# A masked attention and FFN kernel: V laid out in SBUF at a step of 272 words (high part) and 256 words (low part) instead of 258

## What was changed

Each tile of the high part starts 272 words after the one ahead of it instead of 258, each tile of the low part 256 words instead of 258. A word has 4 bytes, so the steps were 1032 bytes and are 1088 and 1024 bytes, both multiples of 64. What is read and written of each tile stays the same (258 and 256 columns). `v_hi` becomes 364 words longer in each partition and `v_lo` 52 words shorter, so all buffers declared behind them move.

```diff
     VW = D + 2
+    VS = D + 16
...
-        v_hi = sb("v_hi", [P, TILES * VW], F32R)
-        v_lo = sb("v_lo", [P, TILES * VW], F32R)
+        v_hi = sb("v_hi", [P, TILES * VS], F32R)
+        v_lo = sb("v_lo", [P, TILES * D], F32R)
...
-                        pe.matmul(attn_ps[t][:, 0:VW], hi, v_tiles[0][:, m], start=(m == 0), stop=False)
-                        pe.matmul(attn_ps[t][:, 0:D], hi, v_tiles[1][:, m, 0:D], start=False, stop=False)
-                        mm = pe.matmul(attn_ps[t][:, 0:VW], lo, v_tiles[0][:, m], start=False, stop=(m == TILES - 1))
+                        pe.matmul(attn_ps[t][:, 0:VW], hi, v_tiles[0][:, m, 0:VW], start=(m == 0), stop=False)
+                        pe.matmul(attn_ps[t][:, 0:D], hi, v_tiles[1][:, m], start=False, stop=False)
+                        mm = pe.matmul(attn_ps[t][:, 0:VW], lo, v_tiles[0][:, m, 0:VW], start=False, stop=(m == TILES - 1))
...
-                lo(v_tiles[1][:, 2 * u:2 * u + 2, 0:D], v_ps[u % 2].rearrange("p (t d) -> p t d", t=2),
+                lo(v_tiles[1][:, 2 * u:2 * u + 2], v_ps[u % 2].rearrange("p (t d) -> p t d", t=2),
                    v_tiles[0][:, 2 * u:2 * u + 2, 0:D]).then_inc(v_split, 1)
```

## The program it belongs to

```python
def gnn(xn, adj):                     # xn = layernorm(x)
    q, k, v = xn @ Wq.T, xn @ Wk.T, xn @ Wv.T
    mask = adj.T
    scores = where(mask, q @ k.T, -1e30)
    attn = where(mask, softmax(scores, axis=1), 0.0)
    return attn @ v
x = x + gnn(layernorm(x), adj)
# then: router softmax, top 2 of 64, capacity 256 per expert, one shared FFN
# h = gelu(xn @ w1.T + b1); y = h @ w2.T + b2; out = x + y * gate
```

## The kernel as it stood

| | |
|---|---|
| time, median of 3 runs | 735.26 us (732.03 to 735.71) |
| profiled execution | 735.74 us, span 734.0 us |
| mean granted clock of TensorE | 0.993 |
| busy: PE, DVE, ACT, POOL | 97%, 68%, 56%, 43% of the span |
| chain that ended last, share of PE | 87% |
| value matmuls L556, L557, L558, 676 each | mean 291, 283, 283 ns |
| score matmuls L478, L479, L480, 780 each | mean 279, 278, 278 ns |
| second FFN product, 208 of each line | mean 286, 285, 284 ns |

### Profiler output for the unedited kernel

How to read it: one execution, slowest core, us unless ns; L and a number is a source line. 1 busy time by engine, 2 the same in 40 slices (tenths; PEclk the granted TensorE clock), 3 DMA queues, 4 the chain that set the end, 5 groups by cost and what they waited for, 6 DMA issues and landing times.

```text
span 734.0 us, 15337 instructions
## 1 busy us (share of the span) xinstructions
PE 708.3 (97%) x5962; PEld 702.6 (96%) x5962; DVE 495.9 (68%) x932; ACT 408.9 (56%) x774; POOL 315.3 (43%) x333
## 2 busy tenths in 40 slices
PE   4999999999999999999999999999978999999996
PEld 3999999999999999999999999999977999999996
DVE  4688666676767878777878777788847456365443
ACT  4653656565565646565655656465647665555442
POOL 5442556464555646464645546464657600000000
PEclk9999999999999999999999999999989999999999
DMA  9101010202020110102020201100055431212200
GB/s 293 55 2 63 1 48 30 77 29 77 16 90 17 55 50 24 69 29 77 30 77 15 91 15 52 55 26 32 18 157 161 132 127 44 87 62 70 87 29 29
DMA packets 28152, 45.81 MB, mean 62 GB/s; under 512 B 3504, under 2 KB 16432, under 8 KB 28080
## 3 DMA queue, kind: packets, MB, share of 16 engines
q1 hardware_dynamic: 27264, 44.25, 18.2%
q10 hardware_dynamic: 816, 0.59, 0.3%
HBM read 31.20 MB, written 13.63 MB: 61 GB/s over the span
## 4 chain that ended last, share of the span: by engine, by line
PE 87%; issue 4%; DVE 3%; POOL 3%; ACT 2%; DMA 1%; SPq 0%; DVEq 0%; POOLq 0%; ACTq 0%
PE score_ps L478 11%; PE score_ps L480 11%; PE score_ps L479 11%; PE attn_ps L556 10%; PE attn_ps L558 10%; PE attn_ps L557 10%; PE attn_ps L478 4%; PE attn_ps L479 4%; PE attn_ps L480 4%; POOL pT_lo L432 1%; PE max_ps L535 1%; DMA ring<-in_x 1%; PE q_ps L480 1%; PE q_ps L479 1%; PE q_ps L478 1%
## 5 line engine op out<-in xcount | busy, mean ns | idle before, releaser
L432 POOL TENSOR_TENSOR pT_lo<-ring,pT_hi 128x512 fp32r<-128x512 f32 x169 | 219.2, 1298 | 229.7 <-ACT ring L776 229.0
L775 ACT ACTIVATE pT_hi<-ring 128x512 fp32r<-128x512 f32 x169 | 106.2, 628 | 202.2 <-DVE ring L968 121.9
L478 PE MATMUL score_ps<-qT_hi,xnT_hi 128*128 128x256 f32 x780 | 217.9, 279 | 0.0
L479 PE MATMUL score_ps<-qT_lo,xnT_hi 128*128 128x256 f32 x780 | 216.8, 278 | 0.0
L480 PE MATMUL score_ps<-qT_hi,xnT_lo 128*128 128x256 f32 x780 | 216.7, 278 | 0.0
L556 PE MATMUL attn_ps<-v_hi,pT_hi 128*128 128x258 f32 x676 | 197.0, 291 | 7.4 <-POOL pT_lo L432 5.8
L557 PE MATMUL attn_ps<-v_lo,pT_hi 128*128 128x256 f32 x676 | 191.3, 283 | 0.0
L558 PE MATMUL attn_ps<-v_hi,pT_lo 128*128 128x258 f32 x676 | 191.2, 283 | 0.0
L903 DVE TENSOR_TENSOR ring<-score_ps,no_edge 128x512 f32<-128x512 f32 x169 | 116.5, 689 | 108.7 <-PE score_ps L480 92.8
L478 PEld LDWEIGHTS score_ps<-qT_hi,xnT_hi 128*128 128x128 f32 x780 | 147.0, 188 | 0.0
L479 PEld LDWEIGHTS score_ps<-qT_lo,xnT_hi 128*128 128x128 f32 x780 | 146.7, 188 | 0.0
(11 more groups left out here) (145 smaller groups left out, 1066.6 us busy)
## 6 DMA issues: line engine op xcount, KB each, us to landing
edges_sb<-in_edges SPq DMA_DIRECT2D x13, 832.0 KB, 4.5
x<-in_x SPq DMA_DIRECT2D x13, 256.0 KB, 2.7
x_out<-x SPq DMA_DIRECT2D x13, 256.0 KB, 2.0
xhatT_out<-rT_hi SPq DMA_DIRECT2D x13, 256.0 KB, 2.1
xhatT_out<-rT_lo SPq DMA_DIRECT2D x13, 256.0 KB, 2.3
qT_hi<-xhatT_out SPq DMA_DIRECT2D x13, 256.0 KB, 2.8
qT_lo<-xhatT_out SPq DMA_DIRECT2D x13, 256.0 KB, 3.0
ring<-x_out SPq DMA_DIRECT2D x13, 256.0 KB, 3.0
```

The source lines that it names most:

```text
L432: g.tensor_tensor(pT_lo[:, h % 3], slot(h), pT_hi[:, h % 3], ALU.subtract).then_inc(probs_split, 1)
L478: pe.matmul(out_ps, lhs[0], rhs[0], start=start, stop=False)
L479: pe.matmul(out_ps, lhs[0], rhs[1], start=False, stop=False)
L775: a.activation(pT_hi[:, h % 3], slot(h), ACT.Exp).then_inc(exp_hi_out, 1)
```

## Timing with the edit

Change in run time: +1.2%.

The kernel with the change takes 742.75 us (median of 6 runs, 741.59 to 745.32) against 734.24 us for the kernel before in the same comparison: ratio 1.0119, 95% interval 1.0104 to 1.0134. It is slower by about 8.5 us. The profiled execution has a span of 741.2 us at a mean granted clock of 0.997; the one of the kernel before had 734.0 us at 0.993, so the clock was, if anything, on the side of the change.

The account below looks back on a forecast made before the run. The prediction took TensorE to bound the kernel where the change acts; faster reading of V would save 2 to 5 us over 2028 value matmuls, taken as 2.5 us, from 735.3 to 732.8 us, range 725.5 to 737.5 us.

Parts of the forecast that it names:

- TensorE bounds the attention, so its rate goes one for one into the time: Between 300 and 400 us TensorE is always busy at full clock; a shorter value product shortens steps almost one for one.
- Aligned rows of V would gain 1 to 2.5 ns a value matmul, about 2.5 us: Value products: aligned V rows gain about 1 to 2.5 ns each, over 2028 matmuls 2 to 5 us, taken as 2.5.
- Two units at other offsets take the same 1.45 us, so the step of 258 words may matter little: Value products of units 1 and 4: different V offsets, both 1.45 us, so the 258-word step's share is doubtful.
- The sum took the reading of V as the only term that counts: Value products: the change can alter only how fast TensorE reads V; 2.5 us taken, ceiling 14 us.
- the contrary case: V rows in phase with weight loads, or moved buffers contended: 1.5 ns a value product, 3 us; slower by over 0.5%: 0.10.

## Afterwards

### Why the prediction was wrong

The cause of the outcome is the move of the buffers behind V, not the layout of V. The change makes the two V buffers longer in each partition, and the query buffers and all others behind them start 1216 bytes later, while the buffers of the normalised x (the xn buffers, which hold the FFN's weights later on), declared ahead of V, stay. With V untouched and only that move made, the kernel took 744.99 us against 734.32 us (+1.43%, interval 1.26 to 1.6); with V in its new layout and the later buffers shifted by 64 bytes more, it took 732.87 us (-0.13%, interval -0.32 to +0.05). What slows down is each matmul that reads one operand from the xn buffers and the other from a moved buffer: a score matmul starts every 119.2 ns instead of 115.0, a query matmul every 118.3 instead of 113.3, one of the first FFN product every 118.5 instead of 113.8.

**TensorE bounds the attention, so its rate goes one for one into the time: right.** Busy time stayed 100% of 300 to 400 us at full granted clock while the matmuls started there fell from 861 to 849. From the first value matmul of block 0 to the first of block 12 the profiled run needed 489.3 us instead of 483.1. The rates account for it: 1824 scores x 4.2 ns = 7.7 us and 120 query matmuls x 5.0 ns = 0.6 us, less 1872 values x 0.8 ns = 1.5 us, is 6.8 us beside the 6.2 measured. The two FFN products would add 624 x 4.7 ns = 2.9 us and 624 x 1.1 ns = 0.7 us, but from their first matmul to their last they took only 1.7 us longer (153.8 us instead of 152.2). Most of what is missing is the clock: the kernel before ran 17 matmuls of the second FFN product at the lower of TensorE's two clock levels (1.2 and not 2.4 GHz), 213 ns apart instead of 118, which cost it 1.6 us, and the changed kernel ran none there. Ahead of the first value matmul the slower rate cost nothing (64.4 us before, 64.0 after).

```profile
723.60:727.10 3.50, 3.50 (x18) 3.50 (x18) 0.26 (x1) 0.00 (x0) 0.00 (x0) 0.51 0.24 80
```

This is the kernel before: us, then PE, PEld, DVE, ACT, POOL; clock 0.51, DMA share, GB/s.

**Aligned rows of V would gain 1 to 2.5 ns a value matmul, about 2.5 us: not met in the kernel as changed.** Averaged over all value matmuls that follow one another without a wait, with starts to the nanosecond, the distance was 120.0 ns before and 119.7 after, 0.7 us over 2028 matmuls. With the later buffers 64 bytes further it was 118.8 ns, a gain of 1.3 ns or 2.6 us, which is what was forecast. But with V untouched and the later buffers moved it was 119.8 ns, so at that place of the probabilities the new layout of V was worth next to nothing. The two times do not give it a value either: 1.0119 for the whole change and 1.0143 for the move alone have overlapping intervals, and at equal granted clock (0.997) single executions took 743.01 and 742.91 us.

**"Two units at other offsets take the same 1.45 us, so the step of 258 words may matter little": a misreading.** Read to 0.01 us, twelve matmuls cannot show a difference under 0.8 ns, and two units are not enough. In the trace of the kernel before, the value matmuls of unit 0 start 117.7 ns apart, those of units 1 and 2 120.2, those of units 4 and 6 121.1, in groups without a wait and the same within 0.6 ns in each block; the kernel with all buffers 64 bytes later repeats these figures. After the change all units lie between 119.1 and 119.9 ns. Units 0 and 6 before:

```profile
311.70 0.28 PE L556 MATMUL attn_ps<-v_hi,pT_hi 128*128 128x258 f32 x1
...
313.12 0.28 PE L478 MATMUL score_ps<-qT_hi,xnT_hi 128*128 128x256 f32 x1
...
329.04 0.28 PE L556 MATMUL attn_ps<-v_hi,pT_hi 128*128 128x258 f32 x1
...
330.49 0.28 PE L478 MATMUL score_ps<-qT_hi,xnT_hi 128*128 128x256 f32 x1
```

These are 1.42 and 1.45 us. Between the units only the tiles of V change their place modulo 256 bytes, by 16 bytes from one unit to the next, so the rows of V do count; the new layout replaced quick and slow units by units of one rate, instead of making all of them quick.

**The sum took the reading of V as the only term that counts: the step that failed.** The prediction saw that every buffer behind V moves, but put this at nothing in its sum and kept it for the contrary case, at 1.5 ns on each value matmul and 3 us (which from 735.3 is 738.3 and not 738.5 us), and looked for the victim among the value matmuls and the cause in other engines. It was worth +10.7 us in the run with that move alone, and it fell on the scores, queries and first FFN product, which do not read V.

|---|---|---|---|
| before | -64 | 115.0 ns | 1 |
| all buffers 64 bytes later | -64 | 115.0 ns | 0.9999 |
| the change, later buffers 64 bytes further | -64 | 115.0 ns | 0.9987 |
| later buffers moved by 32 bytes | -32 | 118.3 ns | 1.0116 |
| queries moved by 64 bytes, buffers behind them by 128 | 0 | 119.2 ns | 1.0138 |
| later buffers moved by 128 bytes | +64 | 117.5 ns | 1.0082 |
| the change | +128 | 119.2 ns | 1.0119 |
| later buffers moved by 1216 bytes | +128 | 119.2 ns | 1.0143 |

The query product, in which the xn buffers are the moving operand and not the stationary one, follows its own distance in the same way: 113.3 to 114.2 ns with `a_hi` at -64, 117.5 ns at -32, 117.5 and 118.3 ns at +64, 118.3 ns at +128. The second FFN product reads its weights from the xn buffers and its hidden layer from the starts of `v_hi` and `v_lo`, at 0 and -32 from them. It was slow all along (118.1 ns), and so gave no measure of what aligned operands cost; the change put `v_lo` at +128 (119.2 ns).

That the distance counts, and not the place of one buffer, is shown by the run in which all buffers moved by 64 bytes: 734.37 us. In the attention the xn buffers and the queries meet only in TensorE, once the queries are written. That its stream of moving rows and its load of the next weights disturb each other in SBUF is the natural reading, but it is argued and not shown, and one thing speaks against its simplest form. In the scores the xn buffers are the stationary operand, in the query product the moving one, and yet both products are quick with the other buffer 64 bytes below the xn buffers (115.0 and 113.3 ns) and slow with it 64 bytes above (117.5 and 117.5 ns). The start of the moving operand minus that of the stationary one is -64 in one quick case and +64 in the other, so this difference alone does not decide the rate. Why stays open. Not shown either is how the loss depends on the distance beyond the five values of the table, nor that 256 is the true period; it is shown only that 1280 bytes more are harmless and 128 more are not.

The Trainium skill, in "SBUF — State Buffer", section "Who interferes with whom", lists two independent read ports for TensorE, one for the moving operand and one for the weights, and says that it never waits on anyone; "TensorE: Matmul & The Clock Gate", section "Step-by-step: what each phase is for", says that loading the next tile's weights does not take read bandwidth from the running matmul. By these the move would have been free. In these fp32r matmuls it was not: 64 bytes of distance between the two operands changed a score matmul from 115.0 to 119.2 ns, and here the measurement decides. It shows that the rate depends on how the two operands lie to each other, not that the two ports collide.

### What to carry to other kernels

A change of one buffer's size moves all buffers declared behind it, and in a kernel bound by TensorE that alone was worth 1.4%: before a layout is judged, put the later buffers back where they were with a few unused words, or move them alone, and compare. When a trace shows back-to-back matmuls of one shape at two rates (averaged over many groups, as one group of twelve is too coarse), compare the start addresses of their two operand buffers in the quick and in the slow group. A gap of 16 words ahead of the right buffer is then a cheap thing to try in either direction.

### What the runs showed that was not expected

The rate of back-to-back matmuls of 256 fp32r columns at full granted clock depends on the distance in SBUF between the buffers of its two operands: 113 to 115 ns a start at the best distance met here and 117 to 120 ns at the others. A move of the buffers behind V by 32 bytes was enough for most of it (a score matmul from 115.0 to 118.3 ns), and one by 128 bytes, expected to be neutral or as bad as the worst, lay between (117.5 ns). The values, too, ran at 117.7 to 121.1 ns by the unit whose tiles of V they read. The slower rate shows neither as idle time nor in the clock; it shows only in the count of matmuls in a stretch (861 against 849 in 100 us) and in the starts of the timeline.
